# Routing in two steps: the index of the first 16 tiles first, ranks summed on TensorE, the last batch's rows scaled later, eight unread products more

**Profile.** One profiled execution on the slowest core, in us unless ns is written; L12 is line 12 of the kernel. 1 busy time (PEld: TensorE's weight loads), 2 busy tenths in 40 slices (PEclk: granted clock), 3 DMA queues, 4 the chain that ended last, 5 costly groups with the idle time before them and its releaser, 6 DMA issues.

```text
span 570.9 us, 13381 instructions
## 1 busy us (share of the span) xinstructions
PE 504.0 (88%) x3905; PEld 478.2 (84%) x3905; DVE 364.7 (64%) x1045; ACT 349.9 (61%) x743; POOL 289.6 (51%) x422
## 2 busy tenths in 40 slices
PE   5687998998998754789999999999999999999990
PEld 4585887887887643679999999999999999999980
DVE  4767888888888878623343456464646556666663
ACT  3564878878878544255555556657575666756551
POOL 0232464454454434254445445776777777654453
PEclk9978999999999955889999999999999999999995
DMA  9350344344442112010000000111111111100000
GB/s 220 121 135 13 94 120 123 98 123 123 96 124 75 40 42 18 10 26 22 17 21 16 21 21 21 35 35 40 31 39 34 36 34 35 38 20 16 20 29 28
DMA packets 47182, 31.54 MB, mean 55 GB/s; under 512 B 12123, under 2 KB 44710, under 8 KB 47126
## 3 DMA queue, kind: packets, MB, share of 16 engines
q1 hardware_dynamic: 42214, 21.77, 14.7%
q0 software_dynamic: 4096, 8.66, 5.7%
q10 hardware_dynamic: 816, 0.41, 0.3%
HBM read 22.13 MB, written 8.69 MB: 54 GB/s over the span
## 4 chain that ended last, share of the span: by engine, by line
PE 56%; DVE 4%; issue 1%; ACT 1%; DMA 0%; POOL 0%; DVEq 0%; ACTq 0%; POOLq 0%
PE ps L1594 26%; PE ps L1619 18%; PE ps L1609 9%; PE ps L1603 1%; PE ps L1452 1%; DMA xs<-rows_dram,idx 0%; DVE lohot L1282 0%; POOL out_dram L1555 0%; PE ps L1466 0%; PE ps L1431 0%; DVE hieq L1281 0%; DVE xs L1788 0%; ACT xs L1666 0%; DVE R L1252 0%; ACT L1694 0%
## 5 line engine op out<-in xcount | busy, mean ns | idle before, releaser
L1594 PE MATMUL ps<-wts,xh 128*128 x620 | 154.2, 332 | 1.3 <-ACT xh L1683 1.3
L1777 DVE TENSOR_TENSOR h<-ps,sg 128x684 f32<-128x684 f32 x78 | 67.6, 866 | 90.5 <-PE ps L1594 78.9
L1572 POOL TENSOR_TENSOR xl<-xT,xh 127x128 fp32r<-127x128 f32 x155 | 68.2, 459 | 96.9 <-ACT xh L1683 93.1
L1619 PE MATMUL ps<-w2s,hT 115*128 (+1 forms) x930 | 116.5, 274 | 0.3 <-DVE xs L1788 0.3
L1619 PEld LDWEIGHTS ps<-w2s,hT 115*128 115x128 f32 (+1 forms) x930 | 109.9, 191 | 0.6 <-issue 0.6
L1594 PEld LDWEIGHTS ps<-wts,xh 128*128 128x128 f32 x620 | 104.5, 190 | 1.5 <-issue 1.5
L1594 PE MATMUL ps<-wts,xl 128*128 x310 | 99.6, 321 | 0.0
L1694 ACT ACTIVATE sg<-ps 128x684 f32<-128x684 f32 x78 | 57.6, 739 | 66.2 <-PE ps L1594 66.2
L1703 ACT ACTIVATE hT<-ps 114x768 f32<-114x768 f32 x78 | 62.9, 807 | 55.8 <-PE ps L1609 55.8
L1788 DVE SCALAR_TENSOR_TENSOR xs<-ps,xs 128x128 f32 x155 | 54.4, 351 | 52.0 <-PE ps L1619 36.3
L1555 POOL DMA_INDIRECT out_dram<-xs,idx x64 | 63.0, 985 | 26.2 <-issue 17.5
(11 more groups left out here) (283 smaller groups left out, 843.1 us busy)
## 6 DMA issues: line engine op xcount, KB each, us to landing
xt<-_attn_hidden_states_dram SPq DMA_DIRECT2D x8, 512.0 KB, 6.2
xres<-_attn_hidden_states_dram SPq DMA_DIRECT2D x7, 512.0 KB, 5.3
rows_dram<-x1s SPq DMA_DIRECT2D x7, 512.0 KB, 3.7
w2s<-in_L_ffn_W_dram SPq DMA_DIRECT2D x8, 171.0 KB
st<-in_L_ffn_Wg_dram SPq DMA_DIRECT2D x8, 171.0 KB, 2.4
st<-in_L_ffn_W_dram SPq DMA_DIRECT2D x8, 171.0 KB, 2.4
stl<-in_L_ffn_Wg_dram SPq DMA_DIRECT2D x8, 171.0 KB, 3.2
stl<-in_L_ffn_W_dram SPq DMA_DIRECT2D x8, 171.0 KB, 4.0
```

Of the source, the lines that this page charges most:

```text
L1572: v.tensor_tensor(xl[0:D - 1, i % 2, u, :], xT[0:D - 1, bass.ds(off[u], P)], xh[0:D - 1, i % 2, u, :].bitcast(F32), ALU.subtract).then_inc ...
L1594: mm = pe.matmul(ps[:, 2 * w + u, 0:HF], a[:, t % 2, u, :], wflat[:, bass.ds(w1[u] + (b + w * HF), HF)], start=(k == 0), stop=(k == 2))
L1619: mm = pe.matmul(ps[:, low(t) + u, 0:D], hT[0:n, t % 2, u, k, :], w2flat[0:n, bass.ds(w1[2 + u] + k * D, D)], start=(k == 0), stop=(k == 2))
L1777: v.tensor_tensor(h[:, t % 2, 0:units(t), :], ps[:, 2:2 + units(t), 0:HF], sg[:, 0:units(t), :], ALU.mult).then_inc(s["h_done"], 1)
```

**Timings so far.**

| what | value |
|---|---|
| time, median of 3 | 577.16 us (577.01 to 577.7) |
| profiled execution, its own time | 573.48 us |
| its span in the trace | 570.9 us |
| TensorE busy | 504.0 us (88% of the span) |
| VectorE busy | 364.7 us (64%) |
| chain that ended last, by engine | PE 56%, DVE 4% |

**Task.**

```python
d2 = sum(xs * xs) + sum(centroid * centroid) - 2.0 * (xs @ centroid.T)
dist = sqrt(maximum(d2, 1e-12))
w, sel = top_k(dist, 2)                 # two of 8 experts for each of 8192 tokens
w = softmax(w)
we = zeros((T, E)).at[arange(T)[:, None], sel].add(w)
for e in range(E):
    h = silu(xs @ Wg[e] + bg[e]) * (xs @ W1[e] + b1[e])
    out = out + we[:, e:e + 1] * (h @ W2[e] + b2[e])
```

**Change tried.**

- The inverse permutation is built in two parts: the first 16 sorted tiles (`NF = 16`), whose `idx` and first gathers follow at once, and the other 48, whose work is spread over the end of the routing and the first expert step (`later_high`, `later_inverse`, `later_rows`, `later_places`).
- The rank of a token in its tile is no longer reduced on VectorE: seven products with the identity add it to the places in PSUM, and each place comes out as one sum, with `R` laid out anew and its mask expanded in advance by GpSimd.
- The last batch's rows are scaled in place (`xt`) by ScalarE in the routing, not at the end of phase 1; their store moves with them.
- The centroid norms are added as the logits leave PSUM; the split of the biases moves to GpSimd's second step.
- Eight products that nobody reads are added on TensorE: three at the end of phase 1, one and four in the routing; two at the routing's end go.

```diff
@@ phase 1, TensorE, tail
+                for _ in range(3):
+                    pe.matmul(ps[:, 3, :], ident, cr[:, 0:512], start=True, stop=True)
@@ phase 1, ScalarE, tail
-                act.wait_ge(s["last_rstd"], 1)
-                for j in range(TB):
-                    nc.scalar.activation(xlast[:, j, :], xt[:, j, :], ACT.Identity, bias=nl[:, j:j + 1], scale=yl[:, j:j + 1]).then_inc(s["last_x1"], 1)
@@ phase 1, SyncE, tail
-                sp.wait_ge(s["last_x1"], TB)
-                sp.dma_start(rows_t[B - 1][:, :, 0:D], xlast[:, :, :]).then_inc(last_out, 16)
@@ top_two
-        link(v.tensor_tensor(part(dist), part(lg), over_t(cn[:, 0, :]), ALU.add))
-        link(v.tensor_tensor(part(dist), part(dist), over_e(sq), ALU.add))
+        link(v.tensor_tensor(part(dist), part(lg), over_e(sq), ALU.add))
@@ route, VectorE
+            link(v.tensor_tensor(prod[:, :, 0:14, :], prod[:, :, 0:14, :], prod[:, :, 14:28, :], ALU.add))
+            v.tensor_tensor(prod[:, :, 0:7, :], prod[:, :, 0:7, :], prod[:, :, 7:14, :], ALU.add).then_inc(s["ranks"], 1)
             dve.wait_ge(s["firsts"], 1)
             link(v.tensor_copy(hl[:, :, 0], V))
             link(v.tensor_tensor(hl[:, :, 1], V, hl[:, :, 0], ALU.subtract))
-            v.tensor_tensor(R..., hl..., short("mask", BR)..., ALU.mult).then_inc(s["split"], 1)
+            dve.wait_ge(s["mask"], 1)
+            v.tensor_tensor(R[:, :, :, :, :].rearrange("p t c b u -> p t (c b u)"), hl...., mask32[:, :, :], ALU.mult).then_inc(s["split"], 1)
             ...
-            for k in (14, 7):
-                link(v.tensor_tensor(prod[:, :, 0:k, :], prod[:, :, 0:k, :], prod[:, :, k:2 * k, :], ALU.add))
-            link(v.tensor_reduce(rank[:, :, :], prod[:, :, 0:7, :].rearrange("p c a t -> p c t a"), AX, ALU.add))
-            dve.wait_ge(s["sum"], 2)
-            v.reciprocal(w1[:, TE:NT], dn[:, TE:NT]).then_inc(s["share"], 1)
             dve.wait_ge(s["places"], 1)
-            link(v.tensor_tensor(pos..., place[:, :, 0, :], rank[:, :, :], ALU.add))
-            link(v.tensor_tensor(posi..., place[:, :, 1, :], pos..., ALU.add))
+            link(v.tensor_copy(posi[:, :], ps[:, 1, 0:NT]))
             ...
+            v.tensor_tensor(hieq1[:, :, :, :], over_c(every, 0, NF), over_m(hib[:, :], every, NF), ALU.is_equal).then_inc(s["high"], 1)
+            dve.wait_ge(s["sum"], 2)
+            v.reciprocal(w1[:, TE:NT], dn[:, TE:NT]).then_inc(s["share"], 1)
+            low_places(0)
+            dve.wait_ge(s["high"], 1)
+            v.tensor_tensor(hihot1[:, :, 1, :, :], hieq1[:, :, :, :], over_m(short("tiles"), every, NF), ALU.mult).then_inc(s["high_tile"], 1)
+            dve.wait_ge(s["need"], 1)
+            v.tensor_scalar(need[:, :], needs, 0.0, None, ALU.is_gt).then_inc(s["need_cp"], 1)
+            low_places(1)
+            dve.wait_ge(s["upto"], 1)
+            link(v.tensor_tensor(upos[:, :], upto, need[:, :], ALU.mult))
+            low_places(2)
+            low_places(3)
+            v.tensor_tensor(uhot..., ALU.is_equal).then_inc(s["unit_hot"], 1)
             dve.wait_ge(s["inverse"], 1)
+            link(v.tensor_copy(inv2[:, 0:2 * NF], ps[:, 3, 0:2 * NF]))
+            v.scalar_tensor_tensor(out=idx[:, 0:NF], ...).then_inc(placed, 1)
+            later_places(0)
+            later_places(1)
             ... the table (steptab), then tabled
+            later_places(2)
+            later_places(3)
@@ route, ScalarE
+            scaled(0, TB // 2)
             for c in range(EARLY):
                 ... copies of tri
             ...
+            scaled(TB // 2, TB)
+            act.wait_ge(s["high"], 1)
+            nc.scalar.activation(hihot1[:, :, 0, :, :], hieq1[:, :, :, :], ACT.Copy, scale=con("part")).then_inc(s["high_place"], 1)
+            later_high(act, 0)
+            later_high(act, 1)
@@ route, TensorE
-            pe.wait_ge(s["tri_cp"], 1)
+            pe.wait_ge(s["tri_cp"], EARLY)
+            idle(1)
             ...
-            pe.wait_ge(s["turned_cp"], 1)
-            turned(EARLY, 0)
             ... the products of "firsts"
+            pe.wait_ge(s["turned_cp"], 1)
+            turned(EARLY, 0)
             ...
+            for a in range(7):
+                pe.matmul(place, short("eye"), prod[:, :, a, :], start=(a == 0), stop=False)
             for c in range(NCH):
                 for b in range(BLK):
-                    mm = pe.matmul(ps[:, 1, 2 * c * CT:2 * (c + 1) * CT], oht..., R..., start=(b == 0), stop=(b == BLK - 1))
+                    for u in range(2):
+                        mm = pe.matmul(place[:, c, :], oht[:, c, b * P:(b + 1) * P], R[:, :, c, b, u], start=False, stop=...)
             ... the product "needs"
+            idle(4)
             ... inverse(c): 16 products each, now of 2 * NF columns and not 2 * NT
+            inverse(2)
+            inverse(3).then_inc(s["inverse"], 1)
             ... the tables
-            for _ in range(2):
-                pe.matmul(ps[:, 7, :], con("ident"), g["cr"][:, 0:512], start=True, stop=True)
+            later_inverse(pe, 0)
+            later_inverse(pe, 1)
@@ experts
+ TensorE: later_inverse(pe, 2) after the first transpose; later_inverse(pe, 3) after the first step's up products and transpose
+ ScalarE: later_high(act, 2) and later_high(act, 3) after the first step's xh
+ VectorE: later_rows(dve) after the first step's h
+ GpSimd: gather(16) waits for the second part of idx
@@ helpers
+        def later_inverse(pe, c):
+            pe.wait_ge(s["high2_place"], c + 1)
+            pe.wait_ge(s["high2_tile"], c + 1)
+            for t in range(c * NT // 4, (c + 1) * NT // 4):
+                mm = pe.matmul(ps[:, 7, 0:2 * (NT - NF)], lohot[:, t // TQ, :, t % TQ], hihot2[...], start=(t == 0), stop=(t == NT - 1))
```

More of the change, by code:

```diff
@@ L39 @@
 BR = PB * CT
+NF = 16
+TQ = 4
+NQ = NT // TQ
 F32 = mybir.dt.float32
@@ L214, in program @@
         onesb = sb("onesb", [P, 1], BF16)
-        xlast = sb("xlast", [P, TB, D])
+        xt = sb("xt", [P, TB, D])
+        yl, nl = (sb(k, [P, TB]) for k in ("yl", "nl"))
         rows_out, rest_in, bias_out, last_out, w_early = (ctx.enter_context(nc.semaphore(k)) for k in ("rows_out", "rest_in", "bias_out", "last_out", "w_early"))
@@ L233, in phase1 @@
     lg, sq, cn, rows_t, x_t, c1 = (g[k] for k in ("lg", "sq", "cn", "rows_t", "x_t", "c1"))
-    rows_out, rest_in, bias_out, last_out, w_early, xlast = (g[k] for k in ("rows_out", "rest_in", "bias_out", "last_out", "w_early", "xlast"))
+    rows_out, rest_in, bias_out, w_early, xt, yl, nl = (g[k] for k in ("rows_out", "rest_in", "bias_out", "w_early", "xt", "yl", "nl"))
     ctx = ExitStack()
@@ L298, in phase1 @@
         mvl = sb("mvl", [P, TB, 2])
-        vl, vhl, yl, yal, ybl, nl = (sb(k, [P, TB]) for k in ("vl", "vhl", "yl", "yal", "ybl", "nl"))
+        vl, vhl, yal, ybl = (sb(k, [P, TB]) for k in ("vl", "vhl", "yal", "ybl"))
         nc8 = sb("nc8", [P, TB, E])
@@ L1027, in step @@
             def step(t, X, Y, T):
+                if Y and not T:
+                    pool.wait_ge(s["bias_in"], 32)
+                    v.tensor_copy(bhi[:, :], braw[:, :]).then_inc(s["bias_split"], 1)
+                    pool.wait_ge(s["bias_split"], 1)
+                    v.tensor_tensor(blo[:, :], braw[:, :], bhi[:, :].bitcast(F32), ALU.subtract).then_inc(s["bias_split"], 1)
                 if X:
@@ L1112, in phase2 @@
         prep = sem("prep")
+        xT = ctx.enter_context(nc.sbuf_tensor("xT", [P, NT * P], F32))
+        lohot = xT[:, NT * P // 2:].bitcast(BF16).rearrange("p (q m j) -> p q m j", m=P, j=TQ)
+        hihot2 = xT[:, NT * P // 8:NT * P // 2].bitcast(BF16).rearrange("p (q b m j) -> p q b m j", b=2, m=NT - NF, j=TQ)
+        hieq2 = ctx.enter_context(nc.sbuf_tensor("hieq2", [P, NQ, NT - NF, TQ], BF16))
+        uhot = ctx.enter_context(nc.sbuf_tensor("uhot", [P, 4, UPAD], BF16))
+        ut = ctx.enter_context(nc.sbuf_tensor("ut", [1, UPAD], F32))
+        inv2 = ctx.enter_context(nc.sbuf_tensor("inv2", [P, 2 * NT], F32))
         block = ctx.enter_context(nc.Block())
-        g = dict(g, xs=xs, gat=gat, placed=placed, tabled=tabled, weights_out=weights_out, xh=xh, xl=xl, hT=hT, prep=prep, sem=sem, block=block)
-        route(nc, g)
-        experts(nc, g)
+        g = dict(g, xs=xs, gat=gat, placed=placed, tabled=tabled, weights_out=weights_out, xh=xh, xl=xl, hT=hT, prep=prep, sem=sem, block=block,
+                 xT=xT, lohot=lohot, hihot2=hihot2, hieq2=hieq2, uhot=uhot, ut=ut, inv2=inv2)
+        rest = route(nc, g)
+        experts(nc, g, *rest)
 def top_two(nc, g, lo, hi, link, second):
     v = nc.vector
-    lg, sq, cn, dist, eq, oh1, oh2, m1, m2, km = (g[k] for k in ("lg", "sq", "cn", "dist", "eq", "oh1", "oh2", "m1", "m2", "km"))
+    lg, sq, dist, eq, oh1, oh2, m1, m2, km = (g[k] for k in ("lg", "sq", "dist", "eq", "oh1", "oh2", "m1", "m2", "km"))
     rev = g["cr"][:, g["c2"]["rev"][0]:g["c2"]["rev"][1]]
@@ L1168, in route @@
```

(117 more changed lines are left out.)

42 lines of the change are left out of this document (15 added, 27 removed).

**Estimate beforehand.** The experts are bound by TensorE, the routing before them by a serial chain mostly on VectorE; 6.1 us at the first product and up to 1 us from a steadier clock make 6.6 us: 570.6 us, range 566.5 to 574 us.

**After the run.** Change in run time: -1.2%.

| | before | after |
|---|---|---|
| time, median | 577.13 us (576.66 to 577.7) | 570.46 us (568.05 to 571.6) |
| ratio to before | 1 | 0.9879, 95% interval 0.9856 to 0.9903 |
| profiled execution, its own time | 573.48 us | 568.05 us |
| its span in the trace | 570.9 us | 566.2 us |
| TensorE busy | 504.0 us (88%) | 510.8 us (90%) |

The kernel became faster by 6.7 us. Each trace shows one execution, and the executions of the changed kernel scatter by 3.5 us; the two spans differ by 4.7 us. The traced execution of the kernel before, at 573.48 us, is 3.2 us faster than the fastest of the six behind its median; the traced one of the changed kernel is its fastest.

A forecast was written before the change was run, and what follows sets the result against it.

The forecast's parts named there:

- The experts are bound by TensorE and run back to back: Experts: bound by TensorE, so the change pays by how much sooner their first product starts, at 243.45 us before.
- The index comes 8.6 us sooner: End of the routing's serial chain: the index, at 238.12 us before, was to come 8.6 us sooner.
- The ranks, the mask and the norm addition: Routing: rank and folds leave the chain, mask multiply shrinks to about 0.5 us, about 3.6 us; norm addition 0.3 us.
- the inverse was to give 4.7 us: Places to index: later high one-hots and a last inverse group of 32 columns, not 128, give about 4.7 us.
- The meeting of the phases hardly moves: End of phase 1: ScalarE's rows leave, but three unread products, 0.95 us each at full clock, last about as long.
- the case that the change loses: Routing and experts: clock stays 0.50, four unread products take 7.6 us, remainder costs experts; about 579 us, slower chance 0.04.
- 2.5 us given back by the remainder: Index to first product: the 48 later tiles' one-hots and inverse products take back about 2.5 us.
- Up to 1 us from a steadier clock: Beyond the 6.1 us at the first product, a steadier clock was to give up to 1 us more.

**Why the prediction was right.**

**The main cause.** The changed kernel has the index of the sorted rows ready 8.50 us sooner and gives 2.85 us of that back before the experts' first product. The part that carries most of the gain is the index in two parts: with that alone undone, the kernel took 575.26 us and not 570.46 us, and before the change 577.13 us. Its 64 inverse products have 32 columns and not 128, and three quarters of the high one-hots stand behind the index. (What comes sooner or later, here and below, is counted from the last forward transform of phase 1, the last steady work that all traces share; other points of time are those of the trace.)

**The experts are bound by TensorE and run back to back, so an earlier first product of theirs is kept.** This held. From the first product to the end it is 327.45 us before and 327.97 us after; of 5.65 us won there, 5.13 us arrive at the end of the trace.

**The index comes 8.6 us sooner.** It was 8.50 us, but the terms were shared out differently. The ranks, the mask and the norm addition were to give 3.9 us between the routing's start and the tokens' places; they gave 3.14 us. The mask multiply `R` fell from 1.38 to 0.81 us and not to 0.5. The two folds of the rank were to leave the chain with it; they stayed, now before `R`, and took 0.69 and 0.92 us where they had taken 0.55 and 0.40 us. And the routing's first addition, which ran beside GpSimd's copy of the mask, took 0.73 us and not 0.29, more than the 0.3 us that the norm addition was to give. From the places to the index the inverse was to give 4.7 us and gave 3.93 us; but without the unread products that stretch takes 7.88 us and not 9.60 us, so the smaller inverse itself is worth 5.65 us. The meeting of the phases, where all engines wait for the last one, was to stay, and came 1.43 us sooner.

**"The meeting of the phases hardly moves."** The mechanism was right and the size was not. ScalarE's scaling of the last rows leaves it, and the three unread products hold it instead: they end at 207.10 us in the trace, where VectorE is done at 204.75 us. Without any unread products the routing starts 3.79 us sooner than before the change, with them 1.43 us. (The move of the rows was not undone by itself.) What was overlooked is that VectorE also gets there sooner, by 1.8 us: one addition of 0.6 us is gone, and two operations that lasted 0.94 and 1.29 us beside GpSimd's bias split last 0.40 and 0.56 us. With GpSimd's split alone put back, VectorE came 1.30 us later again, but the routing started only 0.08 us later, since VectorE idles there for the unread products; the time was 570.19 us, on another chip, and no change of it could be told.

**The four unread products before the inverse were priced only in the case that the change loses.** This was the step with the largest gap. Their price was named there, 7.6 us at clock 0.50, but kept out of the sum. These four took 5.5 us, part of it at 0.50, and VectorE idled 1.91 us for them. With all eight unread products out the kernel took 565.28 us (ratio to before 0.9803, interval 0.9766 to 0.9839, against 0.9879, 0.9856 to 0.9903): the eight cost 4.4 us. With only the three of phase 1 out it took 569.27 us, which can't be told from the changed kernel. The unread products also hid the worth of another part: putting the ranks back on VectorE made no difference in time (569.09 us), since the 2 us by which the places came later fell into VectorE's wait, of which 0.22 us was left.

**2.5 us given back by the remainder, the work for the other 48 tiles.** It was 2.85 us: index to first product went from 5.34 to 8.19 us. The 32 products before the first transpose waited for a ScalarE pass of 0.94 us and took 3.06 us, most of it at clock 0.50; the 16 before the first `up` product waited for another pass, 0.83 us of it on the chain, and took 1.62 us. Before the change this stretch was the first gather's; now the gather is off the chain.

**Up to 1 us from a steadier clock.** Not there. The experts' own stretch became 0.52 us longer. Before the change TensorE's granted clock was 1.00 from 236 to 244 us, so that the first pair of `up` products took 0.58 us, and 0.50 from then to 247 us; in the changed kernel it was 0.50 from 232 to 240 us, and the first pair took 0.94 us. The unread products made no difference to it: without them the experts' stretch was 327.96 us.

That the forecast of 570.6 us fell within 0.2 us of the median is luck. Without the unread products the index comes 12.58 us sooner than before the change, while the forecast had 8.6 us, with the three unread products in the meeting counted and the four before the inverse left out; all eight take 4.08 us back, and the misses cancel. The traces account for 5.1 us of the 6.7 us between the medians. What separates the changed kernel's executions near 568.1 us from those above 570 us stays open; the granted clock was 0.957 in those two and 0.948 to 0.954 in the other four.

**What to carry to other kernels.**

When a long serial preparation feeds a stream, deliver only what the stream's first pieces need, and put the rest into the stream's own first waits: here an index that came 6.6 us earlier by the split left 3.6 us at the first product, because the rest was queued ahead of it. Products that only keep TensorE's clock up must end before anything that waits for TensorE or for a meeting of the engines; check the idle time of the other engines behind them, and whether what runs at the higher clock is on the path at all. A part that seems worthless when undone may be hidden behind such a wait, so undo it once more with the wait gone: summing the ranks on VectorE again made no difference to the changed kernel, but without the unread products it moved the end of the trace by 2.45 us (566.68 us, on another chip, against 565.28 us, with ratios whose intervals overlap).

**What the runs showed of the hardware.**

**VectorE and GpSimd block each other.** In the kernel before, the timeline of VectorE and that of GpSimd show it at the end of phase 1:

```profile
190.56 0.60 DVE L1139 TENSOR_TENSOR dist<-dist,sq 128x384 f32<-128x384 f32 x1
191.19 0.94 DVE L1140 TENSOR_SCALAR dist<-dist 128x384 f32<-128x384 f32 x1
192.16 0.55 DVE L1141 TENSOR_REDUCE r_m<-dist 128x48 f32<-128x384 f32 x1
192.75 1.29 DVE L1142 TENSOR_TENSOR eq<-dist,r_m 128x384 f32<-128x384 f32 x1
```

```profile
191.17 0.74 POOL L1066 CAST bhi<-braw 8x684 fp32r<-8x684 f32 x1
191.99 1.63 POOL L1068 TENSOR_TENSOR blo<-braw,bhi 8x684 fp32r<-8x684 f32 x1
```

These are GpSimd's split of the biases (a cast and a subtraction) and VectorE's choice of experts. The comparison L1142 reads two tiles and starts 0.76 us into GpSimd's subtraction; it ends at 194.04 us, 0.42 us after that one. The reduction L1141, which reads one tile, runs beside the same subtraction in its usual 0.55 us. With the split moved to the second step of phase 1 the slowed operations took 0.40 and 0.56 us, and with it put back a multiply that reads two tiles took 1.87 us and not 0.56. It goes the other way too: in the changed kernel GpSimd's product `wo` (128x128) runs beside VectorE's one-hots from 223.26 us and takes 1.38 us, where it took 0.41 us before the change. The Trainium skill, page "SBUF — State Buffer", section "SBUF: two separate sides", says that the two engines share a pair of ports that only one of them can hold at a time, that a VectorE operation needs it in a two-port mode or, against a GpSimd operation that reads SBUF, with two SBUF inputs, and that whoever starts second waits for the whole instruction. The trace agrees: the slowed VectorE operations end 0.42 us behind GpSimd's end in the kernel before and 0.41 us behind it with the split put back, which is most of their usual 0.56 us.

**A higher clock without a shorter path.** In the traces with and without the unread products TensorE's mean granted clock was 0.957 and 0.948 (0.948 to 0.957 and 0.948 to 0.951 over all executions), and from 226 to 228 us it was 1.00 with them and 0.50 without. But a group of 16 products of 32 columns took 0.71 us there and 0.72 us at 0.50. By the traces these products do not follow the clock; others do: twelve products of 128 columns took 1.49 us at 0.50 and 0.83 us at 1.00, twelve of one column 1.25 us and 0.75 us, and an `up` pair 0.94 us and 0.57 us. The Trainium skill, page "TensorE: Matmul & The Clock Gate", section "What's actually happening", says that "the default state is throttled, and activity releases the throttle"; the windows of the changed kernel agree, with 0.50 from 214 to 222 us, 1.00 from 224 to 230 us, when the four unread products had kept TensorE busy since 220 us, and 0.50 again from 232 us.
